# A sorted table of fp16 halves in 32-bit words, early bias products and a new order of sections

**Profile.** One profiled execution on the slowest core, in us unless ns is written; L12 is line 12 of the kernel. 1 busy time (PEld: TensorE's weight loads), 2 busy tenths in 40 slices (PEclk: granted clock), 3 DMA queues, 4 the chain that ended last, 5 costly groups with the idle time before them and its releaser, 6 DMA issues.

```text
span 983.2 us, 25517 instructions
## 1 busy us (share of the span) xinstructions
PE 874.7 (89%) x7033; PEld 701.8 (71%) x7033; DVE 730.0 (74%) x1866; ACT 575.6 (59%) x963; POOL 499.2 (51%) x454
## 2 busy tenths in 40 slices
PE   4847648569899999999999999999999999999994
PEld 3434525436787887778777887788878888888883
DVE  5778797878979797979788978878776655555551
ACT  4686576446656666675757576755555544455441
POOL 3031653633546574748384756655756534343333
PEclk9858667578999999999999999999999999999997
DMA  7352552433365445644654555445646565434410
GB/s 255 71 175 86 152 188 50 109 81 84 94 94 122 77 108 91 140 81 90 108 117 82 114 97 100 94 77 96 105 89 114 93 137 87 71 58 63 70 21 0
DMA packets 160195, 96.86 MB, mean 99 GB/s; under 512 B 105664, under 2 KB 153664, under 8 KB 160064
## 3 DMA queue, kind: packets, MB, share of 16 engines
q0 software_dynamic: 35040, 42.63, 25.2%
q1 hardware_dynamic: 125024, 52.59, 22.2%
HBM read 41.73 MB, written 46.88 MB: 90 GB/s over the span
## 4 chain that ended last, share of the span: by engine, by line
PE 56%; DVE 20%; ACT 8%; issue 6%; POOL 3%; DVEq 3%; ACTq 1%; DMA 1%; SPq 1%; POOLq 0%
PE HB L1351 9%; PE HB L1354 9%; PE HB L1352 9%; PE HB L1366 4%; PE HB L1368 4%; PE HB L1370 4%; DVE stats L827 3%; PE PM L1276 2%; DVEq L1061 2%; ACT rbuf L643 2%; PE PG L1308 2%; DVE stage L1066 2%; PE PU L1253 2%; PE PG L1309 2%; PE PG L1311 2%
## 5 line engine op out<-in xcount | busy, mean ns | idle before, releaser
L607 POOL DMA_INDIRECT out<-stage,tb x142 | 230.8, 1626 | 170.1 <-ACT stage L736 110.8
L1351 PE MATMUL HB<-stage,w1h 128*128 128x256 f16 x1136 | 281.4, 274 | 5.8 <-issue 2.8
L1352 PE MATMUL HB<-stage,w1h 128*128 128x256 f16 x1136 | 281.3, 274 | 0.0
L1354 PE MATMUL HB<-stage,w1l 128*128 128x256 f16 x1136 | 218.5, 274 | 0.0
L1066 DVE SCALAR_TENSOR_TENSOR stage<-HB,up_scale,stage 128x512 f32<-128x512 f32 x142 | 106.3, 748 | 145.3 <-ACT stage L719 101.9
L586 POOL TENSOR_TENSOR rstd<-var,mhalf 128x4 f32<-128x4 f32 x48 | 65.9, 1373 | 257.3 <-DVE var L907 130.6
L576 POOL DMA_INDIRECT placed_rows<-rbuf,slot x128 | 153.7, 1200 | 41.3 <-issue 36.7
L727 ACT CAST stage<-stage 128x512 f16<-128x512 f32 x142 | 87.4, 615 | 136.7 <-DVE stage L1066 136.7
L719 ACT ACTIVATE stage<-HB,w_inv 128x512 f32<-128x512 f32 x142 | 97.4, 686 | 72.9 <-PE HB L1354 60.7
L1351 PEld LDWEIGHTS HB<-stage,w1h 128*128 x1136 | 111.9, 98 | 28.2 <-issue 11.2
L1352 PEld LDWEIGHTS HB<-stage,w1h 128*128 x1136 | 111.8, 98 | 16.6
(11 more groups left out here) (195 smaller groups left out, 1573.6 us busy)
## 6 DMA issues: line engine op xcount, KB each, us to landing
xa<-placed_rows SPq DMA_DIRECT2D x284, 64.0 KB
xb<-x SPq DMA_DIRECT2D x16, 512.0 KB, 4.3
stage<-w_t SPq DMA_DIRECT2D x8, 1024.0 KB, 5.0
xb<-bout POOLq DMA_DIRECT2D x16, 512.0 KB, 6.2
out<-xb SPq DMA_DIRECT2D x16, 512.0 KB, 3.0
stage<-w_t SPq DMA_DIRECT2D x8, 512.0 KB, 5.8
placed_rows<-pad_row SPq DMA_DIRECT2D x9, 266.0 KB, 3.9
out<-stage,tb POOLq DMA_INDIRECT x142, 3.9
```

Of the source, the lines that this page charges most:

```text
L607: pool.indirect_dma_start(out=out_rows, out_offset=bass.IndirectOffsetOnAxis(ap=tb_token[n][:, g, :], axis=0), in_=y_out[i][:, g, :], in_o ...
L1351: pe.matmul(out_ap, w1h[:, k, cols], xt[i][:, k, :], start=(k == 0), stop=False)
L1352: pe.matmul(out_ap, w1h[:, k, cols], xt[i][:, KD + k, :], start=False, stop=False)
L1354: ins = pe.matmul(out_ap, w1l[:, k, cols], xt[i][:, k, :], start=False, stop=(k == KD - 1))
```

**Starting point.**

- median of 3 runs: 987.06 us (985.07 to 987.51)
- the profiled execution: 984.99 us, span 983.2 us
- TensorE matmul (PE) busy: 874.7 us, 89%
- TensorE weight load (PEld) busy: 701.8 us, 71%
- VectorE (DVE) busy: 730.0 us, 74%
- ScalarE (ACT) busy: 575.6 us, 59%
- GpSimd (POOL) busy: 499.2 us, 51%
- chain that ended last: PE 56%, DVE 20%, ACT 8%, issue 6%

**Reference program.**

```python
x = x + ssm(layernorm(x))       # x @ W_in.T (256 -> 768), clip, scan over time, tanh gate, @ W_out.T, clip, layer norm
r = layernorm(x)
probs = softmax(r @ router_w.T)                 # 8 experts
topk_w, sel = top_k(probs, 2)
h = einsum('td,eid->tei', r, w1)                # 256 -> 2 x 512 for each expert
y = h[..., 512:] * silu(h[..., :512])
x = x + einsum('tei,ehi,te->th', y, w2, combine)   # 512 -> 256, weighted by topk_w
```

**Modification.** The normalised rows `r` of a section get a buffer of their own. ScalarE casts them to fp16 into every second half-word of the row buffer, VectorE writes the rest `r - high` into the other half-words, and these words are scattered, so that the table has the same size. A tile's words are turned as 32-bit words, and TensorE reads the high and the low halves of the turned words with a stride of two. The cast and the subtraction of each tile go. There are four buffers for turned tiles and two for loaded ones (three and four before). At the start, half of the products of the input bias are put ahead of the sum of squares, and the others right behind it. The grid has new steps and a new order within each step.

```diff
-    XB = 3
-    XA = 4
+    XB = 4
+    XA = 2
...
-        "load_x": 0, "stats_x": 16, "root_x": 20, "norm_x": 21, "turn_x_0": 22, "turn_x_1": 24, "high_x_0": 25,
...
+        "load_x": 39, "stats_x": 44, "root_x": 45, "norm_x": 56, "bias": 57, "turn_x_0": 59, "turn_x_1": 60,
...
+    START = (0, 12, 24, 36, 47, 59, 71, 83, 95, 107, 119, 131, 143, 155, 166, 178)
+    FIRST = 0
...
-    WEIGHTS_AT = {"load": 30, "squares": 37, "scale": 39, "low": 42}
+    WEIGHTS_AT = {"load": 68, "squares": 73, "scale": 76, "low": 80}
     WEIGHTS_EVERY = 6
-    TILES_IN_STEP = [0, 0, 0, 2, 4, 4, 4, 4, 4, 3, 4, 3, 5, 4, 3, 5, 4, 4, 14]
-    TILES_FROM = 59
+    TILES_IN_STEP = [0, 0, 0, 4, 3, 4, 3, 4, 4, 4, 4, 4, 4, 5, 5, 2, 2, 4, 15]
+    TILES_FROM = 97
...
-        r = [rbuf[i][:, :, 0:D].bitcast(F32) for i in range(2)]
+        r_halves = [rbuf[i][:, :, 0:D].bitcast(F16).rearrange("p c (d h) -> p c d h", h=2) for i in range(2)]
+        r_high = [r_halves[i][:, :, :, 0] for i in range(2)]
+        r_low = [r_halves[i][:, :, :, 1] for i in range(2)]
...
+            def high_r(b):
+                act.wait_ge(s_r, CT * (b + 1))
                 if b >= 2:
                     act.wait_ge(s_rows[b % 2], scattered(b - 2, b % 2))
-                normed(b, 2, r[b % 2], xb[b % NX], s_r_rstd, s_r)
+                act.copy(r_high[b % 2], r[:]).then_inc(s_rhi, 1)
...
-            def rows_high(j):
-                act.wait_ge(s_turn, j + 1)
-                if j >= XB:
-                    act.wait_ge(s_hid, 2 * (j - XB + 1))
-                act.copy(xt[j % XB][:, 0:KD, :], xtf).then_inc(s_xth, 1)
...
+            def r_low_rows(b):
+                dve.wait_ge(s_rhi, b + 1)
+                dve.tensor_tensor(r_low[b % 2], r[:], r_high[b % 2], ALU.subtract).then_inc(s_rlo, 1)
...
-                else:
-                    dve.wait_ge(s_xtl, j)
-                dve.transpose(xtf.rearrange("p k (b t) -> p b k t", t=B32), xa[j % XA][:, :, :, :]).then_inc(s_turn, 1)
-
-            def rows_low(j):
-                dve.wait_ge(s_xth, j + 1)
-                dve.tensor_tensor(xt[j % XB][:, KD:2 * KD, :], xtf, xt[j % XB][:, 0:KD, :],
-                                  ALU.subtract).then_inc(s_xtl, 1)
+                if j >= XB:
+                    dve.wait_ge(s_hid, 2 * (j - XB + 1))
+                dve.transpose(xt_words[j % XB].rearrange("p k (b t) -> p b k t", t=B32),
+                              xa[j % XA][:, :, :, :]).then_inc(s_turn, 1)
...
                         for k in range(KD):
-                            pe.matmul(out_ap, w1h[:, k, cols], xt[i][:, k, :], start=(k == 0), stop=False)
-                            pe.matmul(out_ap, w1h[:, k, cols], xt[i][:, KD + k, :], start=False, stop=False)
+                            pe.matmul(out_ap, w1h[:, k, cols], xt_halves[i][:, k, :, 0], start=(k == 0), stop=False)
+                            pe.matmul(out_ap, w1h[:, k, cols], xt_halves[i][:, k, :, 1], start=False, stop=False)
...
+            pe.wait_ge(s_wi, 48)
+            bias_products(0, NC)
             pe.wait_ge(s_pool0, 18)
             pe.wait_ge(s_wi_sq, 1)
             pe.matmul(m_square[:, 0:1], onesf[:], wi_square[:], start=True, stop=True).then_inc(s_wi_sum, 1)
+            bias_products(NC, 2 * NC).then_inc(s_bias_mm, 1)
             turn_x(0, 0)
             turn_x(0, 1)
-            pe.wait_ge(s_wi, 48)
-            for j in range(2 * NC):
-                for k in range(KD):
-                    ins = pe.matmul(m_bias[:, j:j + 1], wi[:, k, j * P:(j + 1) * P], bin_[:, k:k + 1],
-                                    start=(k == 0), stop=(k == KD - 1))
-            ins.then_inc(s_bias_mm, 1)
```

More of the change, by code:

```diff
@@ L84, in build @@
     AT = {
-        "load_x": 0, "stats_x": 16, "root_x": 20, "norm_x": 21, "turn_x_0": 22, "turn_x_1": 24, "high_x_0": 25,
[4 rows of a table removed]
[L90 to L93, removed]
-    }
@@ L95, in build @@
-    WEIGHTS_AT = {"load": 30, "squares": 37, "scale": 39, "low": 42}
+        "load_x": 39, "stats_x": 44, "root_x": 45, "norm_x": 56, "bias": 57, "turn_x_0": 59, "turn_x_1": 60,
[3 rows of a table added]
+        "projected_5": 72, "scan": 72, "clip_gate": 73, "gated": 73, "high_z": 74, "low_z": 75,
+        "unproject_0": 75, "unproject_1": 76, "clip_out_0": 77, "root_out": 79, "norm_out": 79,
+        "clip_out_1": 79, "stats_out": 79, "store": 79, "gain": 81, "root_r": 82, "residual": 82,
+        "stats_r": 82, "turn_r_0": 83, "norm_r": 83, "copy_r_0": 84, "turn_r_1": 84, "router": 85,
@@ new lines, in build @@
+        "copy_r_1": 85, "high_r": 86, "logits": 88, "exponentials": 88, "low_r": 88, "choose": 91, "ranks": 92,
+        "place": 95, "scatter_0": 95, "scatter_1": 97, "list_tiles": 98, "scatter_2": 100,
+    }
+    AT_FIRST = {
+        "load_x": 0, "stats_x": 13, "logits": 23, "turn_x_1": 24, "root_x": 27, "store": 29, "projected_4": 31,
+        "unproject_0": 33, "choose": 37, "bias": 40, "place": 41, "projected_3": 43, "low_x_1": 43,
+        "router": 44, "gain": 45, "clip_in": 45, "low_r": 46, "project_0": 48, "projected_2": 50,
+        "project_4": 50, "project_5": 52, "scatter_0": 53, "project_3": 57, "unproject_1": 57, "clip_gate": 59,
+        "low_z": 60, "norm_x": 60, "turn_x_0": 61, "exponentials": 61, "clip_out_0": 62, "turn_r_0": 63,
+        "ranks": 65, "stats_out": 66, "norm_r": 77, "high_x_0": 78, "stats_r": 78, "root_r": 80, "low_x_0": 80,
+        "high_r": 80, "projected_5": 85, "projected_0": 86, "root_out": 86, "copy_r_1": 91, "project_2": 92,
+        "scan": 98, "project_1": 99, "scatter_2": 101, "high_z": 102, "gated": 102, "list_tiles": 104,
+        "residual": 106, "turn_r_1": 107, "high_x_1": 108, "clip_out_1": 111, "copy_r_0": 116,
+        "projected_1": 134, "scatter_1": 145, "norm_out": 153,
+    }
@@ L96, in build @@
+    START = (0, 12, 24, 36, 47, 59, 71, 83, 95, 107, 119, 131, 143, 155, 166, 178)
+    FIRST = 0
+    WEIGHTS_AT = {"load": 68, "squares": 73, "scale": 76, "low": 80}
     WEIGHTS_EVERY = 6
-    TILES_IN_STEP = [0, 0, 0, 2, 4, 4, 4, 4, 4, 3, 4, 3, 5, 4, 3, 5, 4, 4, 14]
-    TILES_FROM = 59
-    GRID = range(max(AT.values()) + SECTIONS * max(NB, len(TILES_IN_STEP) + 1))
+    TILES_IN_STEP = [0, 0, 0, 4, 3, 4, 3, 4, 4, 4, 4, 4, 4, 5, 5, 2, 2, 4, 15]
+    TILES_FROM = 97
+    GRID = range(max(max(AT.values()) + START[-1], SECTIONS * len(TILES_IN_STEP) + TILES_FROM) + 1)
@@ L103, in build, with section @@
              "turn_x_0": 1, "turn_x_1": 1, "high_x_0": 1, "high_x_1": 1, "low_x_0": 1, "low_x_1": 1}
+    def section(name, b):
+        return START[b] + (AT_FIRST if b < FIRST else AT)[name]
     def due(name, at):
-        b, rest = divmod(at - AT[name], SECTIONS)
-        return (b,) if rest == 0 and AHEAD.get(name, 0) <= b < NB else ()
+        return [b for b in range(AHEAD.get(name, 0), NB) if section(name, b) == at]
     def weights_due(name, at):
@@ L128, in thirds_left @@
         return [divmod(t, 3) for t in range(3 * NT - behind, 3 * NT)]
-    TURN_AHEAD, HIGH_AHEAD, LOW_AHEAD = 3, 3, 2
-    turned_with, high_with = {}, {}
+    TURN_AHEAD = 2
+    turned_with = {}
     load_order, load_from = [], 0
     for j in range(NT):
-        earliest = placed_by[j] * SECTIONS + AT["scatter_2"] + 3
+        earliest = section("scatter_2", placed_by[j]) + 0
         turn = max(3 * j - TURN_AHEAD, 0, min(t for t, at in third_at.items() if at >= earliest + 1))
[L137 to L142, removed]
+        assert turn <= 3 * j, j
+        turned_with.setdefault(turn, []).append(j)
         load_from = max(load_from, third_at[3 * max(0, j - 3)], earliest)
@@ L240, in build @@
         wo_raw = o[:, 0:NC, :]
+        r = sb("r", [P, CT, D])
         r_t = sb("r_t", [P, KD, L])
@@ L294, in build @@
                      for i in range(2)] for n in range(2))
-        xt = [stage[i][:, n, :].bitcast(F16).rearrange("p (k q) -> p k q", k=2 * KI)[:, KI:2 * KI, :]
-                  for i in range(2) for n in range(2)][0:XB]
-        xtf = stage[1][:, 1, I2 // 2:I2].rearrange("p (k t) -> p k t", k=KD)
+        xt_words = [stage[i][:, n, I2 // 2:I2].rearrange("p (k t) -> p k t", k=KD) for i in range(2) for n in range(2)]
+        xt_halves = [v.bitcast(F16).rearrange("p k (t h) -> p k t h", h=2) for v in xt_words]
         act_tile = stage2[0][:].rearrange("p k d -> p (k d)").rearrange("p (k q) -> p k q", k=KI)
@@ L307, in build @@
         m_bias = PM[:, 128:128 + 2 * NC]
-        m_viol = PM[:, 140:141]
+        m_viol = HB[2][:, 0:1]
         m_square = HB[0][:, 0:2]
@@ L409, in build @@
         s_rows = [sem(f"s_rows{i}") for i in range(2)]
+        s_rhi = sem("s_rhi")
+        s_rlo = sem("s_rlo")
         s_tiles = sem("s_tiles")
@@ L417, in build @@
         s_turn = sem("s_turn")
-        s_xth = sem("s_xth")
-        s_xtl = sem("s_xtl")
         s_hid = sem("s_hid")
@@ L535, in _ @@
                     load_w2(e)
+                for b in due("load_x", at):
+                    load_x(b)
                 for b in due("store", at):
```

(156 more changed lines are left out.)

**After the run.** Change in run time: +1.7%.

The kernel after takes 1003.9 us (median of 4 runs, 999.46 to 1007.01) against 987.03 us before. The ratio is 1.0171, with a 95% interval of 1.0126 to 1.0217: slower by 1.7%, some 17 us. Its profiled execution took 999.46 us, span 997.7 us, so the trace shows 14.5 us of the loss.

A forecast was written before the change was run, and what follows sets the result against it. From 250 to 700 us TensorE was taken to set the pace, with VectorE close behind. The terms, relief 12, bias products 4 and order 6, gave 987 - 12 - 4 - 6 = 965 us, range 942 to 988.

The forecast's parts named there:

- the new order of sections may tighten the fill: 6 us: In the fill, up to about 250 us, the changed order of sections was to save 6 us.
- TensorE's own work: In the tiles' matmuls, TensorE's work was to stay the same if reading every second half-word cost what a dense read does.
- The relief of VectorE and ScalarE: Nearly all after 250 us: net about 27 us off VectorE and 24 off ScalarE, of which TensorE gains 12 us.
- early bias products: In the opening chain, 4.92 us of bias products were to move under an earlier wait or beside ScalarE's normalisation, saving 4 us.
- Hidden waits: While tiles run, TensorE's busy time was said to hide short waits, since a matmul is counted with 274 ns.
- The slower side that was named: On each section's serial chain, 2.6 us added and not hidden by the new order: about 1000 us; chance of slower 0.14.

**Why the prediction was wrong.**

The forecast was 965 us, range 942 to 988, faster with a chance of 0.78. Measured were 1003.9 us, slower by 1.7%. Prices in us below are worked out from the ratios to the kernel before, as it was timed beside each run (987.03, 985.64 or 984.99 us); the differences of the medians are within 1 us of them.

**The step that failed: "the new order of sections may tighten the fill: 6 us".** The new order was entered as a gain, without a row for it, and only for the fill, the first 250 us in which no tiles run or only a few. It is the main cause of the slower time. With all other parts of the change kept and the old order put back (the grid's steps, the order within a step, the times of weights and tiles), the kernel took 983.45 us, a ratio of 0.9976 to the kernel before; with the new order it is 1.0171. The order costs the difference, 1.95% or 19.2 us. The traces put it behind the fill: up to 250 us the new order has 998 matmuls done and the old one 970, but between 250 and 850 us TensorE is idle for 22.1 of 600 us with the new order and for 7.2 us with the old one. That is 15 us, about as much as the two profiled spans differ (14.9 us).

What such a stop looks like, the largest one shows. The chain of waits of the kernel after (start us, us, what) and its busy time by stretch (us, busy us of PE, PEld, DVE, ACT and POOL, granted clock, DMA share, GB/s):

```profile
271.06 2.37 POOL out L623
...
273.74 0.99 POOL placed_rows L592
274.73 0.30 issue
275.04 3.80 DMA placed_rows<-rbuf,slot
...
281.24 2.72 DMA xa<-placed_rows
...
283.99 0.32 DVE stage L1072
```

```profile
260.00:280.00 20.00, 20.00 (x179) 17.34 (x178) 13.92 (x34) 12.09 (x17) 16.75 (x11) 1.00 0.52 102
280.00:300.00 20.00, 15.25 (x98) 10.15 (x97) 14.74 (x53) 9.16 (x17) 5.09 (x7) 0.83 0.40 72
```

And the same stretch in the kernel with the old order and everything else of the change:

```profile
280.00:300.00 20.00, 20.00 (x167) 15.59 (x165) 14.68 (x51) 15.04 (x27) 9.19 (x10) 1.00 0.35 53
```

GpSimd sends the last rows of a section between its additions to the output; they land at 278.8 us. Only then the first tile with these rows is loaded, VectorE waits 9.2 us for it in its fixed order, and TensorE waits 4.2 us for the turned tile. The mean granted clock of the second stretch is 0.83: read in finer stretches it falls to 0.50, the lower level of 1.2 GHz, near the end of the wait, stays there from 284.8 us, where TensorE works again, to 290.2 us, and is 1.00 after that. The 5.4 us at half speed are another 2.7 us at full speed. In that stretch of 20 us the new order gets 98 matmuls done and the old one 167. "TensorE: Matmul & The Clock Gate" of the Trainium skill (What's actually happening) says that a gate sets the clock by how busy TensorE has lately been; the trace agrees, with 1.00 before the wait and 0.50 behind it.

But the stops lie in several places. Between 240 and 860 us TensorE waits 5.8 us in all for normalised rows and 3.6 us for ScalarE's output of a tile; with the old order it waits 2.5 us for the first, and the second is not among its waits. Moving two parts of GpSimd away from a wait of 52.6 us gave 997.16 us, a ratio of 1.0110 and so about a third of the loss. Giving the tiles their old places under the new order made it worse, 1038.75 us. GpSimd's wait for the places of the rows that it scatters is longer too, 20.2 us against 4.0 us with the old order between 240 and 860 us; it was not moved by itself, and neither was the step from a section's last scatter to its first tile. Which steps of the new order are the bad ones is therefore open; that it is the order of the sections' parts, together with the times of tiles and weights fitted to it, is shown.

**TensorE's own work "is the same, if reading every second half-word costs what a dense read does".** The condition did not hold. A tile takes 8.06 us instead of 7.85 where only tiles run: 4.4 ns for each of 48 matmuls of 128x256. With the strided read as its only change the kernel before took 993.82 us, a ratio of 1.0087 (8.6 us); with the new table and the old order the strided read took 983.45 us and a dense one, which mixes up the numbers of a tile, 974.77 us: by the ratios 0.9976 and 0.9898 that is 7.7 us. It is a second, smaller cause. Under the new order it can't be seen: with a dense read the kernel after took 998.84 us, with an interval that overlaps that of the strided one. In that run's trace the clock was granted at 0.89, 0.89, 0.89 and 0.77 in four stretches of 15 us in which the kernel after had 1.00, which costs 8.4 us and so about the gain. What brought the clock down there is not shown, as TensorE was idle hardly longer than in the kernel after (22.8 against 22.1 us between 250 and 850 us) and waited only 0.3 us before two of the four falls.

**The relief of VectorE and ScalarE, 12 us for TensorE, and 4 us for the early bias products.** VectorE and ScalarE were to lose a subtraction and a cast per tile and to get one of each per section. The sizes of these instructions were about right: the cast and the subtraction per section cost 21.8 and 21.1 us, for which 19.6 and 21.9 had been estimated. The gain was there but smaller. Without the new order and without the strided read the change took 974.77 us against 985.64 us, a ratio of 0.9898: 10.1 us for relief and early bias together, where 16 were forecast. The two were not run apart. The first projection starts at 17.9 us instead of 20.8, and at 17.8 us with the old order put back, which is all that the traces show of the bias products: 3 us of the 4.

**Hidden waits.** The forecast held that TensorE's busy time hides short waits, as a matmul is counted with 274 ns and holds the engine for 0.11 us. Of the 10.1 us that were gained, about 6 are idle time that the profile shows: 15.3 us between 250 and 850 us before, 9.3 us with the new table, old order and dense read. That the others came out of hidden waits is not shown.

**The slower side that was named**, 2.6 us for the added cast and subtraction on each section's chain, about 1000 us, came near the measured time by luck, as the loss came another way. The same cast and subtraction are in the runs of 983.45 and 974.77 us, which are faster than the kernel before, and in the trace of the kernel after no wait of any engine ends with either of them.

The terms by ratio: relief and bias -1.02%, strided read +0.78%, new order +1.95%, together +1.71%. Each is the difference of two of the measured ratios, so the sum closes by itself.

**What to carry to other kernels.**

A new order of the work is a change of its own: give it a term and a sign from rows of the stage where TensorE is full, or run it apart from the change of data that it comes with, since here a gain of 10 us was buried under a loss of 19. With engines that each go through a fixed order, moving one part fits or breaks the places of all others, so that half of a new order put back can be worse than either, as the 1038.75 us show here. Before a layout with a stride goes under a full engine, measure the distance of two tiles in a stretch where nothing else runs: 4 ns are too few to see in one instruction and 8 us in the sum.

**What the runs showed of the hardware.**

An fp16 operand of 128x256 that is read with a stride of two half-words slows TensorE from 7.85 to 8.06 us per tile of 48 such matmuls and 24 dense ones: 4.4 ns on a dense matmul of (7.85 - 6 x 0.44) / 48, or about 109 ns, so 4%. In "SBUF — State Buffer" of the Trainium skill (Door 1: The DMA port swizzle) a stride within a 16-byte line is free, up to eight numbers of bf16, which are as wide as those of fp16; by that rule the strided read would have cost nothing. Here the measurement decides: 4.4 ns per matmul, in the kernel after and alike in the kernel before with the strided read as its only change (8.06 us per tile).

Behind one wait of 4.2 us of TensorE the granted clock was 0.50 (1.2 GHz) for 5.4 us of work, so the stop cost over one and a half times its length (4.2 + 2.7 us). The length of a wait alone does not decide this: in the same trace a wait of 3.1 us, at 732 us, left the clock at 1.00, and in the run with the new order and a dense read it fell to 0.50 at 406 and 648 us behind a wait of 0.3 us, where the 16 router matmuls of 128x8 ran. Under the new order the gain of a faster read was paid back by the clock: between 250 and 850 us 12.0 us were missing with the dense read and 3.4 us with the strided one.
